# Delta layer: raw keys scaled by their lengths, and three convolution steps as ScalarE products added by GpSimd

**Profile.** How to read it: one execution, slowest core, us unless ns; L and a number is a source line. 1 busy time by engine, 2 the same in 40 slices (tenths; PEclk the granted TensorE clock), 3 DMA queues, 4 the chain that set the end, 5 groups by cost and what they waited for, 6 DMA issues and landing times. The chain is left out here.

```text
span 569.2 us, 11161 instructions; the slowest of 8 cores (560.7 to 569.2 us)
## 1 busy us (share of the span) xinstructions
PE 484.9 (85%) x3852; PEld 353.3 (62%) x3852; DVE 416.8 (73%) x1197; ACT 319.9 (56%) x954; POOL 116.6 (20%) x127
## 2 busy tenths in 40 slices
PE   5586797898777899998897978987789999998897
PEld 2355575695462457686665756964675567777665
DVE  2785696785679878888877956866799588996521
ACT  1142794494853358776557933738642578685521
POOL 3000200580210012432410005812100032234100
PEclk9787999799987799999999997999889999999999
DMA  7874697300010200000000000000100200000000
GB/s 170 181 167 104 161 315 209 103 2 0 6 47 0 62 14 1 2 20 2 2 1 0 3 2 0 1 2 4 48 0 37 56 2 2 2 1 3 1 0 18
DMA packets 29847, 24.94 MB, mean 44 GB/s; under 512 B 17440, under 2 KB 28000, under 8 KB 29024
## 3 DMA queue, kind: packets, MB, share of 16 engines
q1 hardware_dynamic: 27408, 22.33, 15.2%
q10 hardware_dynamic: 2384, 1.90, 1.1%
HBM read 21.23 MB, written 3.00 MB: 43 GB/s over the span
## 5 line engine op out<-in xcount | busy, mean ns | idle before, releaser
L250 PE MATMUL bank<-lut_one_hot,lut_diag 128*32 128x344 bf16 (+1 forms) x648 | 29.8, 349 | 13.6 <-DVE lut_one_hot L275 12.9
L1260 POOL TENSOR_TENSOR work<-work,neg_half 128x4 f32<-128x4 f32 x16 | 16.5, 1031 | 112.0 <-DVE work L2018 112.0
L1365 PE MATMUL bank<-g_w,work 128*128 128x512 f32 x56 | 31.4, 700 | 9.3 <-DVE work L1928 5.8
L1928 DVE TENSOR_TENSOR work<-work 128x110 f32<-128x110 f32 (+20 forms) x236 | 38.5, 246 | 0.1
L325 PE MATMUL bank<-ident 128*128 128x512 bf16 x147 | 35.9, 380 | 0.0
L250 PEld LDWEIGHTS bank<-lut_one_hot,lut_diag 128*32 128x32 bf16 x648 | 22.2, 113 | 21.4 <-issue 15.0
L275 DVE TENSOR_SCALAR lut_one_hot<-lut_index_bf,lut_values 128x2752 bf16<-128x2752 bf16 (+1 forms) x28 | 22.3, 854 | 15.9 <-DMA lut_index_bf<-scratch_index 14.9
L1776 DVE SCALAR_TENSOR_TENSOR work<-bank,conv_w,work 128x253 f32<-128x253 f32 (+2 forms) x72 | 29.3, 474 | 6.0 <-ACT work L1593 6.0
L1776 DVE SCALAR_TENSOR_TENSOR work<-psum_scores,conv_w,work 128x253 f32<-128x253 f32 (+2 forms) x72 | 29.1, 474 | 3.4 <-ACT work L1593 3.3
L1491 PE MATMUL bank<-o_w,work 128*128 128x256 f32 x128 | 30.5, 381 | 0.8 <-ACT work L1716 0.8
L1229 POOL TENSOR_TENSOR work<-work 128x512 f32<-128x512 f32 x16 | 21.5, 1342 | 45.3 <-ACT work L1636 45.3
(11 more groups left out here) (282 smaller groups left out, 1310.6 us busy)
## 6 DMA issues: line engine op xcount, KB each, us to landing
qkv_w<-in_qkv_wT SPq DMA_DIRECT2D x1, 3072.0 KB, 24.1
lut_index_bf<-scratch_index SPq DMA_DIRECT2D x16, 172.0 KB, 4.5
gate_up<-in_gate_up SPq DMA_DIRECT2D x1, 2304.0 KB, 13.6
g_w<-in_g_wT SPq DMA_DIRECT2D x1, 2048.0 KB, 26.5
o_w<-in_o_wT SPq DMA_DIRECT2D x1, 2048.0 KB, 16.2
lut_index_bf<-scratch_index SPq DMA_DIRECT2D x12, 128.0 KB, 3.3
down<-in_down SPq DMA_DIRECT2D x1, 1152.0 KB, 16.6
work<-scratch_kk SPq DMA_DIRECT2D x8, 128.0 KB, 2.6
```

The lines of the kernel that those rows point to most:

```text
L250: mm = pe.matmul(out, diag[:, v, part, :], hot[:, (PASSES * c + v) % HOTS, a:b], start=(v == 0 and part == 0), stop=(v == PASSES - 1 and p ...
L1365: mm = pe.matmul(gate_bank[n], w["xnT"][:, k, chunk(c)], C["g_w"][:, k, g * 512:(g + 1) * 512], start=(k == 0), stop=(k == KD - 1))
L1928: dve.tensor_tensor(out, a, b, op).then_inc(inv_part[part], 1)
```

**Timings so far.**

| What | us |
|---|---|
| Median of 3 runs | 571.94 (571.12 to 573.1) |
| The profiled execution's own time | 570.97 |
| Its span, slowest core | 569.2 |
| Spans of the eight cores | 560.7 to 569.2 |
| PE busy | 484.9 (85%) |
| DVE busy | 416.8 (73%) |
| ACT busy | 319.9 (56%) |
| POOL busy | 116.6 (20%) |

**Computes.**

```python
qkv = x @ qkv_w.T
qkv = causal_dwconv_silu(qkv, conv_w)      # y[t] = sum_i w[:, i] * x[t - 3 + i], then silu
q, k, v = split(qkv)
q = l2norm(q) * DK ** -0.5
k = l2norm(k)                              # k * rsqrt(sum(k * k) + 1e-6)
alpha = exp(log_sigmoid(x @ gk_w.T) / 16)
beta = sigmoid(x @ b_w.T)

def step(S, inp):
    q_t, k_t, v_t, a_t, b_t = inp
    S = S * a_t
    delta = (v_t - k_t @ S) * b_t
    S = S + outer(k_t, delta)
    return S, q_t @ S

o = scan(step)
o = o * rsqrt(mean(o * o) + 1e-5) * out_norm_w * silu(x @ g_w.T)
x = x + o @ o_w.T
```

**Patch.**

- The keys stay raw in `kT`: no normalization, second transpose and copy back. `kk` is computed from raw keys, and VectorE scales it by the reciprocal of the squared length (`neg_rk2`). The lengths enter again where values, delta, the scores and the decay to the next chunk are made.
- Convolution steps 5, 6 and 7: ScalarE writes the product of each of the three other taps to a buffer of its own, and GpSimd adds the products. Their places in the program of GpSimd lie ahead of its wait for the inverse. VectorE no longer does these steps; steps 3 and 4 come later in its order.
- ScalarE's order of work is changed, one gate and the projection of step 7 move on TensorE, and the six products of the last network stand four columns of the inverse apart, not three.

```diff
+    tap_product = lambda s, tap: slot((10, 11, 13)[tap] if s % 2 else (2, 6, 7)[tap],
+                                      2 * SEQ).rearrange("p (i n) -> p i n", n=SEQ)
...
-    prev_step = {5 + 3 * n: n for n in range(FTILES)}
+    prev_step = {5 + 4 * n: n for n in range(FTILES)}
...
-            return k_raw[:, 2 * s:2 * s + 2, :]
+            return kT[:, 2 * s:2 * s + 2, :]
...
+    pool_steps = (5, 6, 7)
...
-    gate_bank = [banks[0], banks[4]] + [banks[6 + n % 2] for n in range(2, len(units))]
+    gate_bank = [banks[4], banks[0]] + [banks[6 + n % 2] for n in range(2, len(units))]
...
+            pool.wait_ge(rnorm_ready, 2 * c + 1)
+            pool.tensor_tensor(norm_k[:, c, :], k_eps[:, c, :], rnorm_k[:, c, :], ALU.mult).then_inc(rnorm_ready, 1)
...
+        def convolve_beside_inverse(s):
+
+            pool.wait_ge(conv_first, 2 * (s + 1))
+            for tap in range(TAPS - 1):
+                back = TAPS - 1 - tap
+                pool.wait_ge(taps_ready, (TAPS - 1) * pool_steps.index(s) + tap + 1)
+
+                pool.wait_ge(conv_step, CONV_OPS * s + 2 * tap)
+                y = conv[s % 2][:, :, back:SEQ]
+                pool.tensor_tensor(y, y, tap_product(s, tap)[:, :, 0:SEQ - back], ALU.add).then_inc(conv_step, 2)
...
         decayed_kk(0)
+        for s in pool_steps:
+            convolve_beside_inverse(s)
...
-                pool.tensor_tensor(scaled, delta, per_head(decay[:, 1, DREP * g:DREP * (g + 1)]), ALU.mult).then_inc(decayed_ready, 1)
+                pool.tensor_tensor(scaled, delta, per_head(decay_k[:, DREP * g:DREP * (g + 1)]), ALU.mult).then_inc(decayed_ready, 1)
...
-                mm = pe.transpose(banks[5 + c][:, g * P:(g + 1) * P], k_raw[:, g, chunk(c)], C["ident"])
+                mm = pe.transpose(banks[5 + c][:, g * P:(g + 1) * P], kT[:, g, chunk(c)], C["ident"])
             mm.then_inc(k_tok_mm, 1)
-        open_gate(1)
-        project(3)
+        pe.wait_ge(bgT_ready, 1)
         for c in range(NT):
-            pe.wait_ge(kn_ready, c + 1)
             for g in range(DKV):
-                mm = pe.transpose(banks[5 + c][:, g * P:(g + 1) * P], kn[c][:, g, :], C["ident"])
-            mm.then_inc(kT_mm, 1)
-        for c in range(NT):
-            pe.wait_ge(kT_ready, c + 1)
-            for g in range(DKV):
-                mm = pe.matmul(banks[5 + c][:, g * P:(g + 1) * P], kT[:, g, chunk(c)], kT[:, g, chunk(c)],
+                mm = pe.matmul(kk_bank[c][:, g * P:(g + 1) * P], kT[:, g, chunk(c)], kT[:, g, chunk(c)],
                                start=True, stop=True)
             mm.then_inc(kk_mm, 1)
+        project(3)
+        pe.wait_ge(kk_ready, 1)
+        open_gate(1)
         project(4)
         project(5)
         pe.wait_ge(silu_g_ready, 2)
         decays(0)
...
         for n in range(2, len(units)):
+            if n == 5:
+                project(7)
             if n == len(units) - 1:
-                project(7)
                 scores(0)
                 transpose_queries(0)
...
+            if s in pool_steps:
+                if s == 6:
+                    act.wait_ge(sys_step, 5)
+                for tap in range(TAPS - 1):
+                    for i, tile in enumerate(step_tiles[s]):
+                        last = act.activation(tap_product(s, tap)[:, i, :], banks[2 + s % 2][:, i * SEQ:(i + 1) * SEQ],
+                                              ACT.Copy, scale=C["conv_w"][:, tile, tap:tap + 1])
+                    last.then_inc(taps_ready, 1)
...
+        act.activation(kn0, bank4(banks[5]), ACT.Copy).then_inc(kn_ready, 1)
         open_gate(0)
-        open_gate(1)
         masked_decays(0)
         conv_start(3)
-        for c in range(NT):
-            act.wait_ge(kT_mm, c + 1)
-            act.activation(kT[:, :, chunk(c)], bank4(banks[5 + c]), ACT.Copy).then_inc(kT_ready, 1)
         conv_silu(2)
-        conv_silu(3)
-        conv_start(4)
-        conv_start(5)
+        open_gate(1)
         act.wait_ge(c_mm, 1)
         act.activation(flat(decay), banks[1][:, 64:64 + 2 * DH], ACT.Exp).then_inc(decay_ready, 1)
         act.wait_ge(sys_step, 3)
         act.activation(sys_d, sys_d, ACT.Exp).then_inc(sys_exp, 1)
+        conv_start(4)
         decay_exp(0)
         masked_decays(1)
+        conv_silu(3)
+        conv_start(5)
+        act.wait_ge(rnorm_ready, 2 * NT)
         for c in range(NT):
             act.wait_ge(v_tok_mm, c + 1)
-            act.activation(flat(v_tok[:, c, :, :]), banks[4 if c == 0 else 7], ACT.Copy).then_inc(v_ready, 1)
+            for g in range(DKV):
+                last = act.activation(v_tok[:, c, g, :], banks[4 if c == 0 else 7][:, g * P:(g + 1) * P], ACT.Copy,
+                                      scale=norm_k[:, c, g:g + 1])
+            last.then_inc(v_ready, 1)
         conv_silu(4)
         conv_start(6)
...
-            act.activation(flat(delta), banks[6], ACT.Copy).then_inc(delta_ready, 1)
+            act.activation(flat(delta), banks[6], ACT.Copy, scale=rnorm_k[:, c, g:g + 1]).then_inc(delta_ready, 1)
...
-            dve.tensor_tensor(probsT[f % 2], bank4(banks[1]), gamma, ALU.mult).then_inc(probs_ready, 1)
+            g, c = units[f]
+            dve.wait_ge(rnorm_ready, 2 * NT)
+            dve.scalar_tensor_tensor(probsT[f % 2], bank4(banks[1]), rnorm_k[:, c, g:g + 1], gamma,
+                                     ALU.mult, ALU.mult).then_inc(probs_ready, 1)
...
-            dve.wait_ge(rnorm_ready, c + 1)
-            dve.tensor_tensor(kn[c], bank4(banks[5 + c]), per_head(rnorm_k[:, c, :]), ALU.mult).then_inc(kn_ready, 1)
-        convolve(3)
-        for c in range(NT):
+            dve.wait_ge(sum_k_ready, DKV * (c + 1))
+            dve.tensor_scalar(neg_rk2[:, c, :], sum_k[:, c, :], -1.0, -L2_EPS, ALU.mult, ALU.add).then_inc(k_scale, 1)
+            dve.wait_ge(k_scale, 2 * c + 1)
+            dve.reciprocal(neg_rk2[:, c, :], neg_rk2[:, c, :]).then_inc(k_scale, 1)
+            dve.wait_ge(k_scale, 2 * c + 2)
             dve.wait_ge(kk_mm, c + 1)
-            dve.scalar_tensor_tensor(kk[:, c, :, :], bank4(banks[5 + c]), -1.0, spread(C["incl"], 1, DKV),
-                                     ALU.mult, ALU.mult).then_inc(kk_ready, 1)
+            for g in range(DKV):
+                last = dve.scalar_tensor_tensor(kk[:, c, g, :], kk_bank[c][:, g * P:(g + 1) * P], neg_rk2[:, c, g:g + 1],
+                                                C["incl"], ALU.mult, ALU.mult)
+            last.then_inc(kk_ready, 1)
...
-        convolve(4)
+        convolve(3)
         dve.wait_ge(sys_exp, 1)
         dve.tensor_tensor(sys_d, sys_d, spread(sys_beta, 1, SUB), ALU.mult).then_inc(sys_step, 1)
-        convolve(5)
+        convolve(4)
...
+        dve.wait_ge(rnorm_ready, 2 * NT)
+        dve.tensor_tensor(decay_k.rearrange("p (g r) -> p g r", r=DREP), decay[:, 1, :].rearrange("p (g r) -> p g r", r=DREP),
+                          spread(rnorm_k[:, 0, :], 2, DREP), ALU.mult).then_inc(sys_step, 1)
...
-        convolve(6)
-        convolve(7)
+        dve.wait_ge(conv_step, CONV_OPS * 7 + 2)
         decayed_scores(0)
         transpose_u32(0)
...
+        dve.wait_ge(conv_step, CONV_OPS * 8)
         convolve(8)
```

More of the change, by code:

```diff
@@ L1058, in delta_layer @@
     bg = ar.take(NT, 2 * DH)
-    decay, neg_decay = ar.take(2, DH), ar.take(DH)
+    decay, neg_decay, decay_k = ar.take(2, DH), ar.take(DH), ar.take(DH)
     g_parts = C["g_parts"]
-    sum_k, k_eps, rnorm_k, junk = ar.take(NT, DKV), ar.take(NT, DKV), ar.take(NT, DKV), ar.take(P)
+    sum_k, k_eps, rnorm_k, norm_k, neg_rk2, junk = *(ar.take(NT, DKV) for _ in range(5)), ar.take(P)
     sys_beta, sys_g, sys_c = ar.take(SUB), ar.take(SUB), ar.take(SUB)
@@ L1065, in delta_layer @@
     qT = [ar.take(DREP, SEQ) for _ in range(2)]
-    k_raw, v_raw = qT
+    v_raw = qT[1]
     prev = {"bn6": ar.take(NT, 6), "mean_var": ar.take(NT, 2), "var_eps": ar.take(NT), "rstd": ar.take(NT)}
@@ L1081, in delta_layer @@
     w["xn"] = slot(0, NT * D).rearrange("p (t n) -> p t n", t=NT)
-    kn = [kn0, gamma]
     prev["xn"] = slot(11, NT * D).rearrange("p (t n) -> p t n", t=NT)
@@ L1134, in delta_layer @@
     k_tok_mm, sum_k_ready, k_eps_ready, rnorm_ready = sem("k_tok_mm"), sem("sum_k_ready"), sem("k_eps_ready"), sem("rnorm_ready")
-    kn_ready, kT_mm, kT_ready, kk_mm, kk_ready = sem("kn_ready"), sem("kT_mm"), sem("kT_ready"), sem("kk_mm"), sem("kk_ready")
+    kn_ready, kk_mm, kk_ready = sem("kn_ready"), sem("kk_mm"), sem("kk_ready")
+    kk_bank, k_scale, taps_ready = [banks[0], banks[7]], sem("k_scale"), sem("taps_ready")
     v_tok_mm, v_ready = sem("v_tok_mm"), sem("v_ready")
@@ L1250, in _ @@
             if c == 0:
-                pool.wait_ge(decay_ready, 1)
+                pool.wait_ge(sys_step, 9)
                 pool.wait_ge(delta_ready, n + 1)
@@ L1295, in scores @@
             pe.wait_ge(silu_done, 2 * (q_step(g, 1) + 1))
-            pe.wait_ge(kT_ready, NT)
             if f:
@@ L1313, in transpose_queries @@
             else:
```

(8 more changed lines are left out.)

**Estimate beforehand.** VectorE was taken to bound the preparation up to the inverse, then the DRAM trip in the first pass and TensorE's queue in the second. The sum, -7 + 3.5 = -3.5 us, gave 568.4 us, range 561 to 574.

**After the run.** New time over old: 1.0243, so slower.

The changed kernel took 586.38 us (median of 4 runs, 585.43 to 588.95), beside 572.52 us for the kernel before on the same chip: a ratio of 1.0243, 95% interval 1.019 to 1.0296. It is slower by about 14 us, where 3.5 us less were forecast. All ratios here leave disturbed runs out, while medians are of all runs.

A forecast was written before the change was run, and what follows sets the result against it.

The forecast's parts named there:

- The inverse's start: First pass: kk ready at 153 us, inverse at about 164, some 8 us earlier, of which about 7 are handed on.
- GpSimd beside the inverse: GpSimd's adds within the inverse: slower beside VectorE (1.82 us against a median of 1.27), costing the first pass under 1 us.
- The first product of the last network: Second pass, inverse's fifth column: ScalarE's chain to this product doesn't become shorter, so VectorE stands there some 8 us.
- The spacing: Second pass: with products four columns of the inverse apart, the last one comes about 3 us later.
- The queue behind the last product: Second pass: TensorE's gates and projections start behind the last product and already ended last; 3 to 4 us lost there.
- The shadow of the DRAM trip: Behind the first pass's inverse: taking steps 6 and 7, 4.8 us, off VectorE gives nothing by itself.
- The other side: GpSimd and VectorE slow each other throughout the inverse, step 7 late, second pass loses over 7: about 575 us; slower 0.21.

**Why the prediction was wrong.**

The prediction was 568.4 us, with 561 to 574 as its range; the change made the kernel 2.4% slower, about 586.4 us beside 572.5.

**Cause of the outcome.** The main cause is that GpSimd's full-width adds hold up VectorE's inverse: with adds of four columns, everything else kept, the ratio to the kernel before fell from 1.0243 to 1.0096, 8.4 us. Two more parts lie in the second pass. The last network's products, set four and not three columns of the inverse apart, cost 5.2 us (ratio 1.0152 with three). ScalarE's extra products ahead of the last network's first gate cost about 3.7 us (ratio 1.0179 with one product in place of three); that difference is within the noise of the times, but the first product came 2.1 us earlier without them. The three aren't quite independent: behind the last product TensorE's clock was lower on seven of eight cores of the changed kernel, which cost 1.7 us at the median, and each of the three edits alone gave this same time back. With all three taken away the kernel took 0.9984 of the time before (0.995 to 1.0018), with less work to do. With raw keys kept and the convolution done by VectorE, products three columns apart and all work done, it took 1.001 (0.9969 to 1.0051). So the work on the keys neither won nor lost anything that the times show, and the convolution on ScalarE and GpSimd, with the spacing, made the loss.

**The inverse's start: right, its gain too large.** The product of the keys, kk, ready at 153 us and the inverse at about 164 were forecast; 153.4 and 164.9 were read on the slowest core. The size of the gain was read off one core, the slowest one before, where the inverse started 34.2 us behind the first gate copy. The median of the eight cores was 32.2, and the gain by medians 5.6 us, not 8.

**GpSimd beside the inverse: the step that failed first.** The prediction said that GpSimd would be slower beside VectorE, at a cost of under 1 us to the first pass. It was read from one GpSimd instruction that took 1.82 us in place of 1.27 while VectorE's beside it kept its time. There VectorE had started first, so only GpSimd stood; the price for VectorE was put at nothing. In the changed kernel an inverse instruction of 128x92 took 1150 or 1341 ns for 265 while a GpSimd add of 1.1 to 1.3 us ran, and the first pass's inverse went from 19.0 to 25.8 us, the whole gain of its earlier start and more. The trace has six such instructions of 1.1 to 1.3 us, one for each add, and a seventh at the start of the inverse. With adds of four columns the six were gone and the inverse took 20.2 us. The Trainium skill, "SBUF — State Buffer", section "Who interferes with whom", says that a VectorE instruction with two SBUF inputs contends with a GpSimd instruction that reads SBUF, and that whichever issues first holds what they share for its whole length while the other is blocked. The trace agrees on VectorE's side: inverse instructions of 1.15 to 1.34 us for 0.27 beside adds of 1.1 to 1.3 us. On GpSimd's side it shows more than one instruction's length: the first add stood 9 us through a row of some 48 of VectorE's short instructions, and an add cut to 8 columns still stood up to 9.2. The trace decides here.

**The first product of the last network: no later, it was said.** ScalarE's chain to it was said not to become shorter. It became longer: twelve products took 4.6 us ahead of the first gate, and the product came 3.7 us later by the medians (41.7 for 38.0). The values, scaled by the lengths in eight instructions, took 1.2 us more. With a third of the products left it came 2.1 us earlier again. VectorE stood 10.8 us there, where 8 were forecast. That stand cost nothing by itself: with the products placed at columns 14 to 29 it was 4.2 us, and the first product came no earlier or later.

**The spacing: about right, with a term left out.** From first to last product 3 us more were forecast for four columns in place of three, and 4.4 measured (17.2 for 12.8). Set back to three columns it was 13.8, so the spacing itself is 3.4; with adds of four columns it was 15.8, so GpSimd's adds have about 1.4 in it.

**The queue behind the last product: left out.** It was taken as unchanged, and grew from 20.1 to 23.3 us. Of that, 1.5 us come with the new order, 1.3 of them a wait of the scores for a silu, as the step's projection had moved ahead: in all six edited kernels the queue took 21.6 or 21.7. The other 1.7 are the clock: on the slowest core the gate matmuls took 0.65 us each for 0.44, at a granted clock of 0.66 for 1.00, and on the one core of the changed kernel that had 1.00 the queue took 21.6 too. That the longer gaps between the products brought the clock down is not shown: with one ScalarE product for three they were spread over 18.0 us, more than 17.2, and the clock was 1.00 on seven of eight cores.

**The shadow of the DRAM trip: right.** Taking steps 6 and 7 off VectorE behind the inverse brought nothing: after the first pass's inverse VectorE waited 3.2 us for GpSimd and 2.3 us for the DMA.

**The other side.** The strongest way to a loss was named as GpSimd and VectorE slowing each other all through the inverse, step 7 late and over 7 us lost in the second pass, about 575 us. The blocking did come, and the second pass lost 11.3 us, but by more causes. Step 7 was late, and VectorE stood 14.5 us for its first add in the second pass, but that was not on the path: VectorE's transposes behind it were done at 461.7 us, and TensorE was busy with other work until its joining matmuls at 464.5. From the scores to the join it took 8.1 us before and 8.2 after. The sum had -7 us for the first pass, where +1.5 was measured, and +3.5 for the second, where +11.3 was.

**What stays open.** Why the clock fell on seven cores of the changed kernel, and stayed at 1.00 on most or all with any one of the edits, isn't known; each kernel has one profiled execution. Adds of four columns also shortened the time from the first pass's join to the second pass's first gate copy by 1.7 us (177.4 for 179.1), and what stood in it was not looked into. With all three edits the second pass still joined 2.5 us later than before (1.4 at the first product and 1.5 behind the last, less 0.4 between them) and the first 2.9 us earlier, so that the earlier start of the inverse did win something in the first pass, which the second pass takes back. How much the raw keys and the new order lose by themselves, between nothing and 2.9 us, isn't settled.

**What to carry to other kernels.**

Work put on an idle engine isn't free if it has to read what the busy one reads: price it by the whole length of each instruction, for both engines, and look for the case in which the busy engine is the one that stands. Before moving work to a third engine, follow that engine's queue to the next thing that somebody waits for; here 4.6 us of products stood ahead of a gate that set the rest of the pass. A stage that runs twice with other work beside it needs a sum for each pass.

**What was not expected of the hardware.**

- GpSimd's add of 128x506 stood from 171.2 to 181.3 us beside VectorE's row of instructions of 0.2 to 0.3 us each, and then the next five adds followed at 1.25 to 1.43 us from start to start, beside VectorE instructions of up to 1.34 us. This was so within 0.4 us on all eight cores (9.75 to 10.38 us for the first add). It got its turn at nearly the same place every time: on all eight cores of all six kernels with these adds, full width or 8 columns, it ran beside or just behind the 86th to 88th of the 118 instructions of the first pass's inverse, some 15 us in, though it had begun to wait anywhere from the 37th to the 41st. What is special there isn't known. In the second pass of the kernel with late products the same add stood only from 419.3 us to 423.4, just after VectorE itself had begun to wait for ScalarE at 422.4.
- VectorE's busy time holds such standing: four inverse instructions of 128x92 had a mean of 265 ns in the kernel before and of 744 ns in the changed one, with no idle time shown. A mean that grows with an unchanged shape is the mark to look for.
